# Hidden chunks of a mixture-of-experts layer gated in SBUF in place, six slots of lag instead of four, and the last chunk finished in halves

## What was changed

`LAG` is 6 in place of 4, and with it `hid` has 7 buffers in place of 5 and `hid_hi`/`hid_lo` have 6 in place of 4. Silu always writes `hid`, the gating runs there in place, and the first product waits for silu instead of the gating. The last job is evacuated, transposed, added and stored in two halves. The first batch's normalised input of attention is made half by ScalarE and half by VectorE, one of the warming matmuls ahead of the first slot has half the columns, and the low parts of the weights are made 8 slots later. The tables by kind of job give the same splits as before.

```diff
-GATE_LAG, HI_LAG, LO_LAG, LAG = 1, 2, 3, 4
+GATE_LAG, HI_LAG, LO_LAG, LAG = 1, 2, 3, 6
 NSB = LAG + 1
-NPB = 4
+NPB = 6
-    "split_low": 30,
+    "split_low": 38,
-IDLE_FIRST = 4
+IDLE_FIRST = 3
...
             # ScalarE, silu
                     act.wait_ge(hid_done, n + 1)
-                    act_out = hid_ps[n % NHP][:]
-                    if j < NS:
-                        act_out = hid[:, n % NSB]
-                        if n >= NSB:
-                            act.wait_ge(used, n - NSB + 1)
-                        if n == 0:
-                            act.wait_ge(qk_ready, 2 * NB)
-                    nc.scalar.activation(act_out, hid_ps[n % NHP][:], ACT.Silu, bias=b1[:, j:j + 1]).then_inc(silu_ready, 1)
+                    if n >= NSB:
+                        act.wait_ge(used, n - NSB + 1)
+                    if n == 0:
+                        act.wait_ge(qk_ready, 2 * NB)
+                    nc.scalar.activation(hid[:, n % NSB], hid_ps[n % NHP][:], ACT.Silu, bias=b1[:, j:j + 1]).then_inc(silu_ready, 1)
...
             # VectorE, gating
-                        if n >= NSB:
-                            dve.wait_ge(used, n - NSB + 1)
                         dve.wait_ge(silu_ready, n + 1)
-                        nc.vector.tensor_tensor(hid[:, n % NSB], hid_ps[n % NHP][:], spread[:, r // GC % NGB, r % GC],
+                        nc.vector.tensor_tensor(hid[:, n % NSB], hid[:, n % NSB], spread[:, r // GC % NGB, r % GC],
                                                 ALU.mult).then_inc(gated_ready, 1)
...
             # TensorE, first product
                 if n >= NHP:
-                    wait_hidden(pe, (n - NHP) // NH, (n - NHP) % NH)
+                    pe.wait_ge(silu_ready, n - NHP + 1)
...
             # ScalarE, the normalised input of attention
-                    for k in range(TI):
+                    for k in range(TI if b else TI // 2):
...
             # VectorE, the other half of batch 0
+                    if b == 0:
+                        for k in range(TI // 2, TI):
+                            last = nc.vector.tensor_scalar(xna[:, k], res[:, k, b], mv[ln(2, b)][:, k, 0:1], rstd[ln(2, b)][:, k:k + 1],
+                                                           ALU.subtract, ALU.mult)
+                        last.then_inc(xna_first, 1)
...
             # TensorE, ahead of the slots
             keep_running(IDLE_FIRST)
+            nc.tensor.matmul(ps[7][:, LEFT], p[:, 0, 0:P], p[:, 0, LEFT], start=True, stop=True)
...
             # ScalarE, the last job
+                        if q == LAST:
+                            for cols in (LEFT, RIGHT):
+                                nc.scalar.activation(yT[:, cols], y_ps[q % 2][:, cols], ACT.Identity, bias=sb2sum[:]).then_inc(yT_ready, 1)
...
             # TensorE, the last job
+                        if job(i, c) == LAST:
+                            for k in range(G):
+                                bank = S0 if k < G // 2 else HIDDEN_LAST
+                                if k == G // 2:
+                                    pe.wait_ge(yT_ready, LAST + 2)
+                                turned_back = nc.tensor.transpose(ps[bank][:, k * P:(k + 1) * P], yT[:, k * P:(k + 1) * P], idn[:])
+                                if k % 2 == 1:
+                                    turned_back.then_inc(filled[S0] if k < G // 2 else right_turned, 1)
+                            continue
...
             # VectorE, the last job
+                        if job(i, c) == LAST:
+                            dve.wait_ge(filled[S0], fills(S0, task, "transpose", c) + 1)
+                            nc.vector.tensor_tensor(resid(c)[:, LEFT], ps[S0][:, LEFT], resid(c)[:, LEFT], ALU.add).then_inc(emptied[S0], 1)
+                            dve.wait_ge(right_turned, 1)
+                            nc.vector.tensor_tensor(resid(c)[:, RIGHT], ps[HIDDEN_LAST][:, RIGHT], resid(c)[:, RIGHT],
+                                                    ALU.add).then_inc(right_added, 1)
+                            continue
...
             # SyncE, the last job
+                if job(1, c) == LAST:
+                    for half in range(2):
+                        if half == 0:
+                            sp.wait_ge(emptied[S0], fills(S0, "finish2", "transpose", c) + 1)
+                        else:
+                            sp.wait_ge(right_added, 1)
+                        batches = slice(half * G // 2, (half + 1) * G // 2)
+                        sp.dma_start(dst[:, batches], block_of(c)[:, batches]).then_inc(stored, 16)
+                    return
```

More of the change, by code:

```diff
@@ L57 @@
 SLOTS = NH * len(JOBS)
+LAST = len(JOBS) - 1
+LEFT, RIGHT = slice(0, 256), slice(256, 512)
+HIDDEN_LAST = 0
 ATTEND_SLOTS = 16
@@ L64 @@
     "q": 4, "k": 5, "values": 11, "copy_q": 3, "copy_k": 5, "copy_values": 11, "rotate_q": 7, "rotate_k": 8,
-    "turn_q": 1, "add_q": 5, "turn_k": 1, "add_k": 9, "split": 18, "split_low": 30, "score": (35, 35, 40, 43),
+    "turn_q": 1, "add_q": 5, "turn_k": 1, "add_k": 9, "split": 18, "split_low": 38, "score": (35, 35, 40, 43),
     "maximum": (31, 33, 37, 39), "exp": (32, 33, 37, 44), "weights": (40, 40, 47, 49), "decay": (38, 38, 43, 44),
@@ L118 @@
 BUSY = [any(steps_at(s) for s in range(NH * q, NH * (q + 1))) for q in range(len(JOBS))]
-LO_POOL = [(1, 5, 7, 10, 12, 15, 17) for _ in JOBS]
-LO_DVE = [() if busy else (0, 2, 3, 9, 14) for busy in BUSY]
+KIND = ["busy" if BUSY[q] else ("first" if q == 0 else "last" if q == len(JOBS) - 1 else "early" if q < 3 else "late")
+        for q in range(len(JOBS))]
+LO_POOL_BY = {
+    "first": (1, 5, 7, 10, 12, 15, 17), "early": (1, 5, 7, 10, 12, 15, 17), "busy": (1, 5, 7, 10, 12, 15, 17),
+    "late": (1, 5, 7, 10, 12, 15, 17), "last": (1, 5, 7, 10, 12, 15, 17),
+}
+LO_DVE_BY = {
+    "first": (0, 2, 3, 9, 14), "early": (0, 2, 3, 9, 14), "busy": (), "late": (0, 2, 3, 9, 14), "last": (0, 2, 3, 9, 14),
+}
+HI_DVE_BY = {"first": (), "early": (), "busy": (), "late": (), "last": ()}
+HI_POOL_BY = {"first": (), "early": (), "busy": (), "late": (), "last": ()}
+LO_POOL, LO_DVE, HI_DVE, HI_POOL = [[by[kind] for kind in KIND] for by in (LO_POOL_BY, LO_DVE_BY, HI_DVE_BY, HI_POOL_BY)]
 SPLIT = [tuple(sorted(a + b)) for a, b in zip(LO_POOL, LO_DVE)]
+HI_ACT = [tuple(j for j in s if j not in a + b) for s, a, b in zip(SPLIT, HI_DVE, HI_POOL)]
 PREPARE = {
@@ L341, in program @@
         gated_ready = sem("gated_ready")
-        hi_ready = sem("hi_ready")
+        hi_act, hi_dve, hi_pool = sem("hi_act"), sem("hi_dve"), sem("hi_pool")
         lo_dve = sem("lo_dve")
@@ L346, in program @@
         yT_ready = sem("yT_ready")
+        right_turned, right_added = sem("right_turned"), sem("right_added")
+        xna_first = sem("xna_first")
         u_ready = sem("u_ready")
@@ L397, in wait_hidden, with wait_high @@
                 eng.wait_ge(gated_ready, q * NR + j - NS + 1)
+        def wait_high(eng, q, j):
+            if j in HI_DVE[q]:
+                eng.wait_ge(hi_dve, nth(HI_DVE, q, j))
+            elif j in HI_POOL[q]:
+                eng.wait_ge(hi_pool, nth(HI_POOL, q, j))
+            else:
+                eng.wait_ge(hi_act, nth(HI_ACT, q, j))
         def due(s, task, what):
@@ L484, in store @@
             def store(c):
+                dst = out_by_chunk[c // 2, c % 2:c % 2 + 1].rearrange("o p k d -> (o p) k d")
+                if job(1, c) == LAST:
+                    for half in range(2):
+                        if half == 0:
+                            sp.wait_ge(emptied[S0], fills(S0, "finish2", "transpose", c) + 1)
+                        else:
+                            sp.wait_ge(right_added, 1)
+                        batches = slice(half * G // 2, (half + 1) * G // 2)
+                        sp.dma_start(dst[:, batches], block_of(c)[:, batches]).then_inc(stored, 16)
+                    return
                 sp.wait_ge(emptied[S0], fills(S0, "finish2", "transpose", c) + 1)
-                dst = out_by_chunk[c // 2, c % 2:c % 2 + 1].rearrange("o p k d -> (o p) k d")
                 sp.dma_start(dst, block_of(c)).then_inc(stored, 16)
@@ L494, in _ @@
                     store(c)
-            sp.wait_ge(stored, 16 * NC)
+            sp.wait_ge(stored, 16 * (NC + 1))
         @block.gpsimd
@@ L570, in stages, with high_or_low @@
                     inv_std(c, 1)
-            def low_part(s):
+            def high_or_low(s):
                 for q, j in behind(s, HI_LAG):
+                    if j in HI_POOL[q]:
+                        n = q * NH + j
+                        if n >= NPB:
+                            pool.wait_ge(used, n - NPB + 1)
+                        wait_hidden(pool, q, j)
+                        nc.gpsimd.tensor_scalar(hid_hi[:, n % NPB], hid[:, n % NSB], 1.0, 0.0, ALU.mult, ALU.add).then_inc(hi_pool, 1)
                     if j in LO_POOL[q]:
                         n = q * NH + j
-                        pool.wait_ge(hi_ready, nth(SPLIT, q, j))
```

(30 more changed lines are left out.)

## The program it belongs to

```python
x = x + attn_a(layernorm(x))      # softmax(Q K^T) * 0.9^|n-m| @ V, Q and K rotated
x = x + ffn(layernorm(x))
x = x + attn_b(layernorm(x))      # state = tanh(state*exp(A) + Bu_t);  y = C state + C_b + D x
x = x + ffn(layernorm(x))

def ffn(x):                       # 64 routed experts of width 32, 8 chosen per token; 2 shared ones of width 256
    w = top8(softmax(x @ router_w + router_b)), normalised
    routed = sum_e w[:, e] * (silu(x @ w1[e] + b1[e]) @ w2[e] + b2[e])
    shared = sum_s silu(x @ sw1[s] + sb1[s]) @ sw2[s] + sb2[s]
    return routed + shared
```

## The kernel as it stood

| what | value |
|---|---|
| median of 3 runs | 695.37 us (695.27 to 695.42) |
| profiled execution, its own time | 695.32 us |
| its span | 693.5 us |
| granted TensorE clock, mean | 0.997 |
| PE busy | 667.6 us (96%) |
| VectorE busy | 503.4 us (73%) |
| ScalarE busy | 446.6 us (64%) |
| GpSimd busy | 322.1 us (46%) |
| the chain that ended last | PE 79%, VectorE 13%, issue 3%, ScalarE 3% |
| PE busy in 200:300, 300:400, 400:500, 500:600 us | 95.13, 96.46, 98.20, 99.60 us of 100 |
| PE busy in 600:680 us | 80.00 us of 80 |
| silu L643, bank to bank, and bank to `hid` | 652 and 678 ns |
| gating L783, out of the bank | 682 ns |

### Its profile

One profiled execution on the slowest core, in us unless ns is written; L12 is line 12 of the kernel. 1 busy time (PEld: TensorE's weight loads), 2 busy tenths in 40 slices (PEclk: granted clock), 3 DMA queues, 4 the chain that ended last, 5 costly groups with the idle time before them and its releaser, 6 DMA issues.

```text
span 693.5 us, 10307 instructions
## 1 busy us (share of the span) xinstructions
PE 667.6 (96%) x2913; PEld 456.6 (66%) x2913; DVE 503.4 (73%) x1676; ACT 446.6 (64%) x1186; POOL 322.1 (46%) x307
## 2 busy tenths in 40 slices
PE   8999989899999899999989999999999999999997
PEld 4677767676666656666656576666766667777664
DVE  3777797659577887859696958687686866676563
ACT  5666635566557667766767666777667774666663
POOL 3767651554544435353626343544335352635242
PEclk9999999999999999999999999999999999999999
DMA  6743205648483829091837457483919391939390
GB/s 203 181 100 104 47 17 121 138 96 163 95 164 86 173 52 206 25 215 22 185 75 168 91 127 147 90 169 79 195 28 214 73 212 29 209 89 214 88 213 16
DMA packets 54112, 85.24 MB, mean 123 GB/s; under 512 B 6692, under 2 KB 15528, under 8 KB 53928
## 3 DMA queue, kind: packets, MB, share of 16 engines
q1 hardware_dynamic: 54056, 84.60, 56.5%
HBM read 76.18 MB, written 4.19 MB: 116 GB/s over the span
## 4 chain that ended last, share of the span: by engine, by line
PE 79%; DVE 13%; issue 3%; ACT 3%; POOL 2%; POOLq 0%; DVEq 0%
PE bank L1005 18%; PE bank L1021 9%; PE bank L1023 9%; PE bank L1022 9%; PE bank L919 6%; PE bank L1002 4%; PE bank L996 4%; PE bank L946 4%; PE bank L997 3%; PE bank L937 3%; DVE hid L783 3%; PE bank L970 2%; DVE u L807 2%; PE bank L1048 1%; PE bank L981 1%
## 5 line engine op out<-in xcount | busy, mean ns | idle before, releaser
L577 POOL TENSOR_TENSOR hid_lo<-hid,hid_hi 128x512 fp32r<-128x512 f32 x112 | 144.0, 1286 | 294.3 <-ACT hid_hi L653 294.3
L643 ACT ACTIVATE bank<-bank,b 128x512 f32<-128x512 f32 x256 | 167.0, 652 | 74.2 <-PE bank L1023 72.1
L783 DVE TENSOR_TENSOR hid<-bank,spread 128x512 f32<-128x512 f32 x256 | 174.4, 682 | 46.3 <-PE bank L1002 27.9
L1005 PE MATMUL bank<-hid,w 128*128 128x512 f32 x366 | 186.7, 592 | 0.0
L1021 PE MATMUL bank<-xh,w1l 128*128 128x512 f32 x320 | 178.3, 557 | 0.8 <-DVE hid L783 0.8
L807 DVE SCALAR_TENSOR_TENSOR u<-st,aexp,bank 128x2 f32<-128x2 f32 x512 | 108.1, 211 | 76.8 <-ACT st L659 74.2
L659 ACT ACTIVATE st<-u 128x2 f32<-128x2 f32 x512 | 103.7, 203 | 92.6 <-DVE u L807 92.4
L1022 PE MATMUL bank<-xl,w1h 128*128 128x512 f32 x320 | 126.5, 395 | 0.0
L1023 PE MATMUL bank<-xh,w1h 128*128 128x512 f32 x320 | 126.2, 394 | 0.0
L1021 PEld LDWEIGHTS bank<-xh,w1l 128*128 128x128 f32 x320 | 60.5, 189 | 37.8 <-issue 21.5
L653 ACT CAST hid_hi<-hid 128x512 fp32r<-128x512 f32 x137 | 83.4, 609 | 1.0 <-DVE hid L783 0.9
(11 more groups left out here) (104 smaller groups left out, 868.3 us busy)
## 6 DMA issues: line engine op xcount, KB each, us to landing
spread<-gates SPq DMA_DIRECT2D x256, 256.0 KB, 9.3
turned<-raw SPq DMA_DIRECT2D x32, 128.0 KB, 2.3
w<-W SPq DMA_DIRECT2D x10, 256.0 KB, 3.0
res<-X SPq DMA_DIRECT2D x8, 256.0 KB, 4.2
gates<-gateT SPq DMA_DIRECT2D x16, 128.0 KB, 2.2
gateT<-gates SPq DMA_DIRECT2D x16, 128.0 KB, 6.2
out<-res SPq DMA_DIRECT2D x8, 256.0 KB, 9.8
rope<-ropes SPq DMA_DIRECT2D x1, 1024.0 KB, 7.4
```

The source lines that it names most:

```text
L577: nc.gpsimd.tensor_tensor(hid_lo[:, n % NPB], hid[:, n % NSB], hid_hi[:, n % NPB].bitcast(F32), ALU.subtract).then_inc(lo_pool, 1)
L643: nc.scalar.activation(act_out, hid_ps[n % NHP][:], ACT.Silu, bias=b1[:, j:j + 1]).then_inc(silu_ready, 1)
L783: nc.vector.tensor_tensor(hid[:, n % NSB], hid_ps[n % NHP][:], spread[:, r // GC % NGB, r % GC], ALU.mult).then_inc(gated_ready, 1)
L1005: nc.tensor.matmul(y[:], w2[:, cols], hid[:, n % NSB], start=(j == 0), stop=(j == NH - 1)).then_inc(used, 1)
```

## A guess before measuring

TensorE was taken to bound the feed-forward slots, leaving only stalls to win: 695.4 - 4 (middle) - 1.4 (close) - 0.4 (start) = 689.6 us. As middle gains are often partly given back, 690.4 us was forecast, range 687.0 to 693.6.

## Timing with the edit

Slower: a run takes 3.5% more time than it did.

The changed kernel takes 720.45 us (median of 4 runs, 718.09 to 723.08) against 695.35 us: a ratio of 1.0349, 95% interval 1.0319 to 1.0379. It is 25 us slower, where 690.4 us had been forecast. The profiled execution took 718.09 us; its span is 716.3 us, 22.8 us more than before.

A forecast was written before the change was run, and what follows sets the result against it.

The forecast's parts named there:

- TensorE bounds the kernel in the slots: Feed-forward slots: PE busy 80.00 of 80 us from 600 us on, 95 to 99.6 of 100 before; only stalls can be won.
- The likeliest case: Whole kernel: 690.4 us, with 4 us won in the middle, 1.4 at the close and 0.4 at the start.
- the strongest way to slower: Gating reading both operands from SBUF, stretched from 682 ns to about 1 us beside GpSimd, holds VectorE up: about 702 us.
- First products that wait for silu rather than the gating: Middle: the first product's weights waited 35 times for the gating, 12.0 us in total; 2 us of it counted as won.
- The deeper lag: Middle: two more slots for the low part win 3 of the 4.5 us that second products stood still for GpSimd.
- The close: End of kernel: low-part stall of 0.61 us goes, evacuation and addition in halves overlap by 0.5 us; 1.4 us won altogether.
- the start: First transposes behind 7.36 us of warming matmuls: half a matmul less gives 0.4 us, if VectorE's half input is ready.
- The sum of the gains: Whole kernel: middle 4 us, close 1.4 us and start 0.4 us, from 695.4 to 689.6 us.

## Afterwards

### Why the prediction failed

The main cause of the 25 us: the gating now reads both its operands from SBUF, and such a VectorE operation and a GpSimd operation that reads SBUF shut each other out. The gating's mean went from 682 to 873 ns, 49 us of VectorE time over 256 of them. With that part alone on the kernel before, the time was 721.63 us (ratio 1.0367); with that part alone undone, 693.66 us (0.9936); with the change whole, but GpSimd's low part of the hidden chunks replaced by a memset that reads nothing, 696.91 us (1.0008). The rest of the change, taken together, makes the kernel faster; that the later slot of the weights' low parts costs some of it is possible and not shown.

The Trainium skill, page "SBUF — State Buffer", section "SBUF: two separate sides", says that the port pair shared by VectorE and GpSimd is locked for a whole instruction, also between a VectorE operation with two SBUF inputs and a GpSimd operation that reads SBUF. The trace agrees: the gating took 0.678 us alone, 1.065 us on average where it met a GpSimd operation, and 0.687 us beside a GpSimd memset.

Step by step through the prediction:

- **TensorE bounds the kernel in the slots, and the change takes no matmul away.** Right for the kernel before, with 95 to 100% busy there. But it made the middle look safe: TensorE's bound left no room for gain, not no room for loss.
- **The likeliest case took the gating as unchanged at 682 ns. This is the step that failed.** The prediction named a slower gating as the strongest way to slower, but at 0.07, as if no row bore on it. One did: in the kernel before, VectorE's 25 low parts, with both operands in SBUF and the same 128x512 elements, took 873 ns on average against 682 for the gating out of the bank. Fifteen of them met a GpSimd operation, and took 1.00 us on average, up to 1.68; the ten others 0.68. That is the same 873 ns that the gating then took, in part by luck: the share that met GpSimd was 15 of 25 there and 129 of 256 here. The row, from the groups of the kernel before:

```profile
L793 DVE TENSOR_TENSOR hid_lo<-hid,hid_hi 128x512 fp32r<-128x512 f32 x25 | 21.8, 873 | 13.8 <-ACT hid_hi L653 13.8
```

- **The price of that way was too small as well.** The gating beside a working GpSimd was put at about 1 us, and 1.065 us was measured; but the kernel was put at 702 us for it and came to 720. Missing in that price were GpSimd's own holding up (24.4 us more busy), the passage from the scan to ScalarE and from there to the transposes, and the clock. In the profiled run's 22.8 us, TensorE's busy time grew by 7.1 us, and the rest of the span, in which it stood, from 25.9 to 41.6 us. The granted clock can account for the first: six stretches of 3.4 us at 1.2 GHz, each behind a stall, against one before, are 8.5 us by estimate. It does not account for most of the 25 us: with the low part's reads taken away, 20.4 us stood at half the clock too, and the kernel was 23.5 us faster than the changed one.
- **First products that wait for silu rather than the gating, 2 us.** No run shows this gain. In the changed kernel the wait did not go: ScalarE itself came late, and the weights of the first product waited 12.9 us for silu, against 12.0 us for the gating before. With the low part's reads taken away they waited 1.2 us, and the kernel was at 696.91 us, no faster than before; other contention was left in it.
- **The deeper lag, 3 us for low parts.** The mechanism was right: TensorE's wait of 4.5 us for low parts vanished. (Of these 4.5 us 0.61 lie in the close; the prediction put them all outside it.) With the gating out of the bank and the weights' low parts at their old slot, lag 6 took 689.47 us and lag 4 took 694.97 us, 5.5 us. A part of that is a stall near 97 us that fell away by its timing, and the low clock behind stalls: 10.2 us at half the clock in the profiled run with lag 4, none with lag 6.
- **The close, 1.4 us, and the start, 0.4 us.** In the trace the start gave 0.63 us and the evacuation to the end 0.65 us. Start and close alone, at lag 4, took 694.97 us against 696.97, ratio 0.9987, not to be told from nothing.
- **The sum of the gains, 5.8 us, was of the right size, in part by luck.** The change without its SBUF gating had the ratio 0.9936, which is 4.5 us; with the weights' low parts at their old slot too it was 0.9897, which is 7.2 us. Neither kernel has the 2 us of the first product in it, and both have gains or losses at the stall near 97 us and by the clock that the sum did not contain. The prediction failed on a cost that it put at nothing, not on the gains.

### What to carry to other kernels

Before a VectorE operation's PSUM operand is moved to SBUF, look in the profile for one that already has both operands in SBUF and compare its mean with the same shape out of a bank; where GpSimd is busy (46% here) the difference is a first estimate of what the move will cost per instruction (it was 191 ns in both places here), and GpSimd pays too. A mean well above the shortest instance is a sign of two lengths: look at the instances beside the other engine. A deeper lag hides a late operand only from the product it feeds; a delay of VectorE comes back through whatever else is in its list, here the scan and the transposes.

### What the runs showed of the hardware that was not expected

- A VectorE operation shut out this way can be kept out for a whole row of GpSimd operations that follow without a gap, or be let in between two of them. The same subtraction took 6.18 us, ending 0.28 us after the last of six GpSimd operations, 3.72 us in the kernel before, ending 0.28 us after the last of three, and 0.97 us in the changed kernel, where it got in after the first. What decides between them is not shown.
- In the changed kernel, six stalls of TensorE of 1.9 to 3.3 us had 3.4 us at half the granted clock behind them, but five others of 1.8 to 2.9 us had none (one of 2.9 us ended at 240.05 us). In the kernel before, seven waits of at most 1.6 us for the scan's input had none either.
- A GpSimd memset of 128x512 beside a gating with two SBUF operands cost it nothing (0.687 us), though it writes SBUF.
